# Two mixture-of-experts layers on one core: rows sent unscaled, scaling and Silu moved into the first experts, a merge without GpSimd

## The chip, the cores and the metric

The kernel runs on one core of a Trainium2 chip. The metric is the device time of one execution in microseconds; the number given for a kernel is the median of several executions. The engines are called PE (TensorE), DVE (VectorE), ACT (ScalarE), POOL (GpSimd) and SP (SyncE, which only issues DMAs here).

## What is computed

Two layers of the same shape over x of 32 x 256 x 128 (8192 tokens of 128 features), all in float32. Each layer does

```
xn = layernorm(x)                       # over the 128 features, eps 1e-5
s  = mixer(xn)                          # layer 0: linear attention; layer 1: a decayed recurrence with gate
g  = silu(ffn(xn))                      # mixture of 8 experts, 128 -> 512 -> 128
x  = x + s * g
```

Layer 0's experts take one choice per token. The chosen expert normalizes its row again (mean and variance of an already normalized row, so this is a factor close to one per row, here called the ratio), applies its own gain and bias per feature, a hidden layer with Relu, and adds the row itself and a bias:

```
disp = onehot * x ; xn = (disp - mean) * rsqrt(var + 1e-5) * ln_g + ln_b
y = disp + relu(xn @ W1 + b1) @ W2 + b2
```

Layer 1's experts take two choices per token (softmax over the two best router logits), with Gelu and no norm of their own. 

## The kernel before, in words

The 8192 tokens are 64 tiles of 128 (NT = 64), worked in groups of 4 tiles (G = 16 groups) or pairs of groups (PAIRS = 8, 8 tiles each). SBUF keeps X (the residual), XN (the normed rows), S (the mixer's output). PSUM is used by bank numbers written out in the code. Every engine's order of work is written out by hand; engines meet through counting semaphores, and five barriers (L248: each engine drains and waits for all five) cut the program into stages. `hold` (L243) is a wait followed by a semaphore increment, used in loops whose counter is a register.

**Attention (to barrier 1).** ACT normalizes rows (L918) with scales that DVE makes per batch of groups (`BATCHES`, `variances` L1161, `scales` L1185; ACT's Sqrt in `root` L912). PE turns the group (L604), makes router logits (L620) and the projections (L641). DVE chooses the expert per pair (`choose` L1207), counts (`count` L1223) and writes slot numbers (`slots` L1235). POOL's `pool_dispatch` (L499) multiplies a group of XN by the ratio into one of two STAGE buffers (L509), copies two tag columns beside it (L511) and writes each tile's rows to DRAM (`disp`) at their slots by an indirect DMA (L518), four per group. The slots of groups 2p and 2p+1 come out of pair p. In the same stage ACT makes decay matrices TOEP (L960), POOL cuts them to triangles (`cut_heads` L523) and DVE adds a diagonal (L1503). The tables that say which expert a tile of 256 slots belongs to are made in `tiles` (L1253); SP waits for them, loads the first weights, and after the barrier the first rows.

**First experts (to barrier 2).** 39 tiles of 256 rows, software pipelined: at step t PE turns tile t+1 (L731), multiplies tile t by W1 (L740) and tile t-1 by W2 (L750). DVE reads the row's token number into DST (L1546), copies turned rows out of PSUM with gain and bias (L1573), and adds the bias of the experts' output (L1595), for which it copies it first (L1583). ACT applies Relu (L1019). POOL writes y to DRAM by token number (L450). SP loads rows and weights four tiles ahead (L396).

**Merge (to barrier 3).** Eight pairs. SP fetches y (L491) into two buffers; POOL adds XN (L546); ACT applies Silu (L880); DVE multiplies by S (L1281); POOL adds X (L550); DVE takes moments (L1289) and the small variance operations (L1127 to 1146); ACT takes the root (L884); DVE inverts (L1294) and applies mean and scale (L1302); ACT copies the result to XN (L888) and the turned rows out of PSUM (L891); PE turns (L575) and makes the router logits of layer 1 (L583); DVE adds the router bias (L1309) and chooses, first for 48 tiles (L1339).

**Recurrence (to barrier 4).** Sixteen groups. DVE forms token differences and four mixes (L1661, L1669), PE projects (L790), ACT copies k, v and r (L1066), POOL forms the products of k and v for heads 0 to 11 (L1910, three operations per group) and DVE those of 12 to 15 (L1710), PE multiplies with TOEP (L811, L812), DVE multiplies by r (L1685) and sums (L1691), ACT squares (L1078), and so on to the gate (L1731). POOL also sends layer 1's rows in this stage (`pool_send` L412): per group SP copies XN to STAGE by DMA (L358), POOL copies slot numbers and tags (L424, L425), waits for its copies and the DMA, and issues eight indirect DMAs (L430).

**Second experts (to barrier 5) and combine.** As the first experts, 71 tiles with Gelu, and a final pass over x.

Within `act_recurrence`'s loop body the order is `keep_kvr` (g+1), `squares` (g-1), `roots` (g-1), `keep_s` (g-2), and on. The end of `pool_dispatch` and the experts' store wait for all their DMAs, and the barrier follows.

```
for b in range(3, len(BATCHES)):        # L474, DVE attention body: later batches of scales
    if g == ROOT_AFTER[b] + 1: scales(b)
```

## Time and profile before

| | us |
|---|---|
| median of 3 executions | 1087.01 (1086.47 to 1088.29) |
| the profiled execution | 1081.98 |
| its span, first to last instruction | 1080.2 |
| PE busy | 867.6 (80%) |
| DVE busy | 712.7 (66%) |
| POOL busy | 575.6 (53%) |
| ACT busy | 458.2 (42%) |
| mean granted PE clock | 0.896 |

```profile
PE   3788985999994059579999999994999999999800
DVE  5588695444441598899999999994344444444358
ACT  4467631444442374214343444442444444444355
POOL 3257574345553751256787888874355555555500
PEclk9899997999998555689999999997999999999955
```

Each digit is a fortieth of the span (27 us) and the busy tenths of the engine in it; PEclk is the granted PE clock in tenths of full speed (10 is 2.4 GHz, 5 is 1.2). The stages of the text above are, in slices, about 0 to 6, 7 to 12, 13 to 15, 16 to 27, 28 to 37 and 38 to 39.

### The profile page before, as it was taken

The page shows a single profiled execution, that of the slowest core. Times are in us where ns is not written, and L with a number is a line of the kernel's source. Part 1 is how long each engine was busy: PE and PEld are TensorE (multiplying, and loading weights), DVE is VectorE, ACT ScalarE, POOL GpSimd, SP SyncE. Part 2 cuts the span into 40 slices and gives each one's busy share as a digit, 9 for nine tenths or more (in the row PEclk, how much of TensorE's full clock was granted, in tenths as well). Part 3 has the DMA queues.
Part 4 walks back from the last instruction along what each step waited for, and adds up shares of the span by engine and source line. Part 5 has one row for each costly group of instructions (what it writes and reads, how often), then busy time and mean ns, then how long its engine had stood idle before and what let it go on. Part 6 is the DMA issues. An engine that isn't in the chain of part 4 may idle for free.

```text
span 1080.2 us, 21146 instructions
## 1 busy us (share of the span) xinstructions
PE 867.6 (80%) x5592; PEld 788.8 (73%) x5592; DVE 712.7 (66%) x1863; ACT 458.2 (42%) x960; POOL 575.6 (53%) x582
## 2 busy tenths in 40 slices
PE   3788985999994059579999999994999999999800
PEld 2677874989994049368888888883999999999800
DVE  5588695444441598899999999994344444444358
ACT  4467631444442374214343444442444444444355
POOL 3257574345553751256787888874355555555500
PEclk9899997999998555689999999997999999999955
DMA  7901014667771310111121111133566777776478
GB/s 200 404 31 36 26 46 147 168 201 215 210 209 56 107 39 1 59 40 40 60 69 54 64 59 64 44 96 101 166 208 209 211 216 210 210 210 200 133 214 258
DMA packets 174839, 142.86 MB, mean 132 GB/s; under 512 B 14638, under 2 KB 150540, under 8 KB 173516
## 3 DMA queue, kind: packets, MB, share of 16 engines
q1 hardware_dynamic: 161612, 115.13, 36.2%
q0 software_dynamic: 13184, 27.22, 7.3%
q8 instruction: 19, 0.31, 0.1%
q14 instruction: 24, 0.20, 0.1%
HBM read 90.80 MB, written 43.11 MB: 124 GB/s over the span
## 4 chain that ended last, share of the span: by engine, by line
PE 44%; POOL 17%; DVE 16%; issue 12%; DMA 4%; ACT 3%; POOLq 2%; DVEq 1%; SPq 0%; ACTq 0%
PE PS L750 17%; PE PS L740 17%; POOL disp L430 9%; POOL XN L1910 5%; PE PS L731 2%; PE PS L647 2%; DMA ybuf<-ARENA,DST 2%; POOLq L250 1%; POOL disp L518 1%; PE PS L583 1%; DVE ARENA L1669 1%; DMA ARENA<-ybuf 1%; DVE ARENA L1158 1%; DVE ARENA L1289 1%; DVE ARENA L1302 1%
## 5 line engine op out<-in xcount | busy, mean ns | idle before, releaser
L450 POOL DMA_INDIRECT ybuf<-ARENA,DST x220 | 212.9, 968 | 233.5 <-DVE ARENA L1595 197.7
L1019 ACT ACTIVATE ARENA<-PS,ARENA 128x256 f32<-128x256 f32 x440 | 172.3, 474 | 250.3 <-PE PS L740 213.2
L750 PEld LDWEIGHTS PS<-XN,ARENA 128*128 128x128 f32 x1760 | 213.5, 192 | 5.8
L750 PE MATMUL PS<-XN,ARENA 128*128 128x128 f32 x1760 | 214.2, 275 | 0.0
L740 PE MATMUL PS<-ARENA,XN 128*128 128x256 f32 x880 | 210.9, 383 | 2.6 <-DVE ARENA L1576 1.2
L740 PEld LDWEIGHTS PS<-ARENA,XN 128*128 128x128 f32 x880 | 160.2, 192 | 21.7 <-issue 2.5
L811 PE MATMUL PS<-XN,TOEP 128*128 128x256 f32 x512 | 154.7, 384 | 6.5 <-DVE ARENA L1685 6.5
L430 POOL DMA_INDIRECT disp<-STAGE,POS_ST x128 | 128.9, 1007 | 51.1 <-issue 36.0
L1910 POOL TENSOR_TENSOR XN<-ARENA 128x1024 f32<-128x1024 f32 x48 | 93.7, 1984 | 52.7 <-ACT ARENA L1066 52.2
L812 PEld LDWEIGHTS PS<-XN,TOEP 128*128 128x128 f32 x512 | 98.1, 192 | 13.6
L518 POOL DMA_INDIRECT disp<-STAGE,POS x64 | 64.1, 1002 | 73.9 <-DVE POS L1251 57.3
L812 PE MATMUL PS<-XN,TOEP 128*128 128x128 f32 x512 | 99.1, 275 | 0.0
L1595 DVE TENSOR_TENSOR ARENA<-PS,ARENA 128x256 f32<-128x256 f32 x110 | 46.6, 424 | 77.4 <-PE PS L750 77.4
L811 PEld LDWEIGHTS PS<-XN,TOEP 128*128 128x128 f32 x512 | 78.6, 194 | 7.5 <-issue 7.5
L1565 DVE COPY ARENA<-COLS 128x4 f32 x110 | 21.9, 199 | 65.3 <-issue 62.1
L790 PE MATMUL PS<-WT,ARENA 128*128 128x128 f32 x384 | 48.6, 285 | 17.1 <-DVE XN L1710 8.9
L575 PE MATMUL PS<-IDENT,ARENA 128*128 128x128 f32 x64 | 15.7, 427 | 57.0 <-DVE ARENA L1302 57.0
L790 PEld LDWEIGHTS PS<-WT,ARENA 128*128 128x128 f32 x384 | 45.7, 198 | 21.6 <-issue 12.3
L1066 ACT ACTIVATE ARENA<-PS 128x512 f32<-128x512 f32 x48 | 25.2, 598 | 70.6 <-PE PS L790 70.6
L575 PEld LDWEIGHTS PS<-IDENT,ARENA 128*128 128x128 f32 x64 | 12.7, 226 | 58.1 <-DVE ARENA L1302 58.0
L731 PE MATMUL PS<-IDENT,ARENA 128*128 128x128 f32 x220 | 43.0, 279 | 12.8 <-DMA ARENA<-disp 12.8
L1669 DVE SCALAR_TENSOR_TENSOR ARENA<-ARENA,COLS 128x512 f32<-128x512 f32 x64 | 48.4, 818 | 2.3 <-DVE S L1393 0.9
(237 smaller groups left out, 1465.5 us busy)
## 6 DMA issues: line engine op xcount, KB each, us to landing
XN<-in_L_ffn_w SPq DMA_DIRECT2D x142, 256.0 KB
XN<-in_L_ffn_W SPq DMA_DIRECT2D x78, 256.0 KB
ARENA<-disp SPq DMA_DIRECT2D x110, 130.0 KB, 2.6
disp<-XN SPq DMA_DIRECT2D x10, 1040.0 KB, 15.4
ARENA<-ybuf SPq DMA_DIRECT2D x32, 256.0 KB, 4.4
X<-in_L_attn_x SPq DMA_DIRECT2D x16, 256.0 KB, 4.0
ARENA<-ybuf SPq DMA_DIRECT2D x8, 512.0 KB, 4.1
ARENA<-XN SPq DMA_DIRECT2D x16, 256.0 KB, 2.3
```

The costliest lines, as they stand in the source:

```text
L430: pool.indirect_dma_start(out=disp[la], out_offset=bass.IndirectOffsetOnAxis(ap=POS_ST[par][:, i, j:j + 1], axis=0), in_=STAGE[par][:, j, ...
L450: pool.indirect_dma_start(out=ybuf, out_offset=bass.IndirectOffsetOnAxis(ap=DST[:, q, h:h + 1], axis=0), in_=F_Y[q % 2][:, h, :], in_offse ...
L518: pool.indirect_dma_start(out=disp[0], out_offset=bass.IndirectOffsetOnAxis(ap=POS[:, 0, g * GT + j:g * GT + j + 1], axis=0), in_=STAGE[pa ...
L731: last = pe.transpose(PS[:, par, h * P:(h + 1) * P], F_D[q][:, h, 0:D], IDENT[:])
L740: last = pe.matmul(PS[:, 2 + 2 * par + c // 2, (c % 2) * SLOT:(c % 2 + 1) * SLOT], F_W1[q][:, c * P:(c + 1) * P], F_X[par], start=True, st ...
L750: last = pe.matmul(PS[:, 6 + par, h * D:(h + 1) * D], F_H[par][:, c, h * P:(h + 1) * P], F_W2[q][:, c, :], start=(c == 0), stop=(c == FC - 1))
L790: last = pe.matmul(PS[:, 1 + i, j * D:(j + 1) * D], R_MIX[:, i, j * P:(j + 1) * P], WT[:, i, :], start=True, stop=True)
L811: pe.matmul(pv, TOEP[:, 4 * c + h, 0:P], kv, start=True, stop=False)
L812: last = pe.matmul(pv[:, 1::2, :], TOEP[:, 4 * c + h, P:2 * P], kv[:, 0::2, :], start=False, stop=True)
L1019: last = nc.scalar.activation(F_H[par][:, c, :], PS[:, 2 + 2 * par + c // 2, (c % 2) * SLOT:(c % 2 + 1) * SLOT], func, bias=F_PAR[par][:, ...
L1669: last = v.scalar_tensor_tensor(out=R_MIX[:, i, :].rearrange("p (s t) -> p s t", s=2), in0=R_XX.rearrange("p (s t) -> p s t", s=2), scalar ...
L1910: pool.tensor_tensor(KV[par].rearrange("p (a m n) -> p a m n", n=HN, m=HN)[:, of_heads, :, :], k.unsqueeze(2).to_broadcast([P, HEADS, HN, ...
```

## The change

- XN and the tags become one array XN_ROWS of 130 columns per tile; indirect DMAs of both layers send from it directly. STAGE, POS_ST, POOL's multiplication and the DMA copies go. The ratio is written into the second tag column and travels with the row.
- Start of attention: other orders on PE, ACT and DVE; one memset moves from POOL to DVE, another to the head of POOL's list. Decays, cuts and diagonals come two groups earlier (DVE's use at g = 8 to 11); `tiles` is split and comes at g = 15.
- First experts: ACT scales the rows (F_Z) before PE turns them; DVE adds row and bias (F_U) instead of copying the bias; ACT applies Silu to y before POOL stores it. SP loads rows 0 and 1 before the barrier, the others after it.
- Merge: written out without loops. All eight fetches are issued at once (each waits for the fourth before it to land), into eight buffers; POOL has no work; DVE gates, adds, takes moments and makes scale and shift; ACT writes the normed rows to XN.
- Recurrence: POOL's part is written out; `squares` goes ahead of `keep_kvr`, and at the end ahead of `keep_s`. SP loads the first rows of the second experts before the barrier.

The diff, cut to its core:

```diff
-        XN = sb("XN", [P, NT, D])
+        XN_ROWS = sb("XN_ROWS", [P, NT, ROW])
+        XN, TAG = XN_ROWS[:, :, 0:D], XN_ROWS[:, :, D:ROW]
...
             def send(g):                               # pool_dispatch
                 pool.wait_ge(N0.xn_made, g + 1)
                 pool.wait_ge(N0.rs_made, batch_of(g) + 1)
-                pool.tensor_tensor(STAGE[par][:, :, 0:D], XN[:, g * GT:(g + 1) * GT, :],
-                                   N_SM[:, RATIO, g * GT:(g + 1) * GT].unsqueeze(2).to_broadcast([P, GT, D]), ALU.mult)
-                pool.tensor_copy(STAGE[par][:, :, D:ROW], TAG[:, g * GT:(g + 1) * GT, :]).then_inc(D0.staged, 1)
                 pool.wait_ge(N0.pos_made, g // 2 + 1)
+                for tile in range(g * GT, (g + 1) * GT):
+                    pool.indirect_dma_start(
+                        out=disp[0], out_offset=bass.IndirectOffsetOnAxis(ap=POS[:, 0, tile:tile + 1], axis=0),
+                        in_=XN_ROWS[:, tile, :], in_offset=None).then_inc(sent[g % 2], 16)
...
-                if 6 <= g < 14:
-                    cut_heads(range(2 * (g - 6), 2 * (g - 5)))
+                if 4 <= g < 12:
+                    cut_heads(range(2 * (g - 4), 2 * (g - 3)))
...
+            def scale(t, q, use):                      # act_experts, layer 0
+                act.wait_ge(rows_in[q], 16 * (use + 1))
+                act.wait_ge(f.turned, t + 1)
+                for h in range(HALVES):
+                    last = nc.scalar.activation(F_Z[q % 2][:, h, :], F_D[q][:, h, 0:D], ACT.Identity,
+                                                scale=F_D[q][:, h, D + 1:D + 2])
+                last.then_inc(E0.scaled, 1)
+            def silu(t, q):
+                act.wait_ge(E0.summed, t + CREDIT + 1)
+                nc.scalar.activation(F_Y[q % 2], F_Y[q % 2], ACT.Silu).then_inc(f.y_kept, 1)
+            def both(t, q, use):
+                scale(t + 2, (q + 2) % WB, use + (q + 2) // WB)
+                hidden(t, q)
+                silu(t - 1, (q - 1) % WB)
...
+                if la == 0:                            # out_bias, DVE
+                    hold(v, E0.summed, t + 1)
+                    v.tensor_tensor(F_U[par], F_D[q][:, :, 0:D], b2.to_broadcast([P, HALVES, D]), ALU.add
+                                    ).then_inc(f.b2_made, 1)
...
             def body(t, q, use):                       # load, SP, layer 0
-                hold(sp, f.xf_made, t + CREDIT - WB + 1)
+                hold(sp, E0.scaled, t - WB + 1)
+                hold(sp, f.b2_made, t - WB + 1)
...
+            for i in range(PAIRS):                     # sp_fetch_pairs
+                if i >= YB:
+                    sp.wait_ge(got[i % YB], 16 * (i // YB))
+                sp.dma_start(M_Y[i], rows[:, i * PT:(i + 1) * PT, :]).then_inc(got[i % YB], 16)
...
+            def apply(i):                              # act_merge
+                act.wait_ge(s.rs_made, i + 1)
+                for j in range(PT):
+                    last = nc.scalar.activation(XN[:, i * PT + j, :], X[:, i * PT + j, :], ACT.Identity,
+                                                scale=M_SM[i % 4][:, 7, j:j + 1], bias=M_SM[i % 4][:, 8, j:j + 1])
+                last.then_inc(s.xn_made, 1)
+            root(0)
+            for i in range(1, PAIRS):
+                apply(i - 1)
+                if i >= 2:
+                    keep(i - 2)
+                root(i)
+            apply(PAIRS - 1)
+            keep(PAIRS - 2)
+            keep(PAIRS - 1)
...
+            for i in range(PAIRS + 1):                 # dve_merge
+                if i < PAIRS:
+                    gate(i)                            # M_Y[i] *= S
+                if i > 0:
+                    inverses(i - 1)
+                if i < PAIRS:
+                    add(i)                             # X = M_Y[i] + X
+                if i > 0:
+                    shifts(i - 1)
+                if i < PAIRS:
+                    moments(i)
+                if i > 2:
+                    logits(i - 3)
...
             turn(0)                                    # pe_linear_attention
-            turn(1)
             pe.wait_ge(cols_kept, 1)
             logits(0)
+            turn(1)
+            turn(2)
+            logits(1)
             pe.wait_ge(wa_in, WA_PARAMS)
             project(0)
-            logits(1)
-            for g in range(2, LEAD):
-                turn(g)
-                logits(g)
+            logits(2)
+            turn(3)
+            logits(3)
...
+                if g == G - 1:                         # dve_linear_attention, body
+                    begins()
                 divide(g)
+                if g == G - 1:
+                    tiles()
...
+            for s in (D0.sent0, D0.sent1):             # SP, before barrier 1
+                sp.wait_ge(s, 16 * GT * G // 2)
+            load_rows(sp, 0, 0, 0)
+            first_weights(sp, 0, 0)
+            load_rows(sp, 0, 1, 1)
+            barrier(sp, 1)
+            first_weights(sp, 0, 1)
+            for t in range(2, WB):
+                load_rows(sp, 0, t, t)
                 first_weights(sp, 0, t)
...
+            for g in range(G):                         # POOL, recurrence
+                if g + 1 < G:
+                    kv_products(g + 1, (g + 1) % 2)
+                if g == 0:
+                    pool.wait_ge(slots_made, 1)
+                send(g)
```

## Rows read from the trace of the kernel before

**Rows 1.** Stages: bounds, us; busy PE, PEld, DVE, ACT, POOL; clock; DMA; GB/s:
```profile
0.00:183.60 183.60, 139.42 (x840) 120.98 (x840) 128.73 (x388) 95.92 (x218) 96.71 (x138) 0.93 0.37 129
183.60:348.50 164.90, 148.09 (x1014) 138.53 (x1014) 70.92 (x273) 61.09 (x156) 75.50 (x78) 0.96 0.62 174
348.50:435.50 87.00, 41.49 (x192) 40.52 (x192) 68.42 (x222) 41.27 (x44) 38.59 (x16) 0.50 0.17 49
435.50:749.30 313.80, 270.73 (x1700) 237.40 (x1700) 285.19 (x388) 118.41 (x176) 227.32 (x208) 0.95 0.19 61
```
**Rows 2.** Chain of waits at stage ends (start us, us, what):
```profile
174.56 3.67 DMA disp<-STAGE,POS
178.32 5.30 POOLq L250
...
348.54 4.20 DMA ARENA<-ybuf
...
749.72 4.36 DMA ARENA<-disp
```
**Rows 3.** Timeline of DVE, attention (start, us, instruction, [idle before <-releaser]):
```profile
42.68 0.46 DVE L1457 TENSOR_TENSOR ARENA<-PS,BLOCK 128x288 f32<-128x288 f32 x1 [9.99 <-PE PS L659]
...
57.59 1.75 DVE L1176 TENSOR_TENSOR ARENA<-ARENA 128x16 f32<-128x16 f32 x1
```
**Rows 4.** Timeline of ACT, start of attention:
```profile
30.85 1.65 ACT L921 ACTIVATE XN<-X,ARENA 128x128 f32<-128x128 f32 x4 [3.69 <-DVE ARENA L1192]
```
**Rows 5.** Groups of POOL, 42 to 183 us (busy, mean ns | idle before):
```profile
L518 POOL DMA_INDIRECT disp<-STAGE,POS x64 | 64.1, 1002 | 73.9 <-DVE POS L1251 57.3 <-issue 15.5 <-POOL STAGE L511 0.8
L509 POOL TENSOR_TENSOR STAGE<-XN,ARENA 128x512 f32<-128x512 f32 x15 | 15.8, 1052 | 0.3
```
**Rows 6.** Timeline of PE, end of attention:
```profile
173.52 2.29 PE L668 MATMUL PS<-ARENA 128*128 128x144 f32 x8 [4.62 <-DVE ARENA L1457]
```
**Rows 7.** All ACT instructions of the first experts, 184 to 342 us:
```profile
L1019 ACT ACTIVATE ARENA<-PS,ARENA 128x256 f32<-128x256 f32 x156 | 61.1, 474 | 92.1 <-PE PS L740 87.5 <-issue 4.6
```
**Rows 8.** Timeline of DVE, one tile of the first experts:
```profile
270.18 0.17 DVE L1546 CAST DST<-ARENA 128x2 uint32<-128x2 f32 x1 [0.18 <-DMA ybuf<-ARENA,DST]
270.39 0.54 DVE L1573 TENSOR_SCALAR ARENA<-PS,ARENA 128x256 f32<-128x256 f32 x1
```
**Rows 9.** Timeline of PE, the same tiles:
```profile
267.84 1.89 PE L740 MATMUL PS<-ARENA,XN 128*128 128x256 f32 x8
...
271.57 1.89 PE L740 MATMUL PS<-ARENA,XN 128*128 128x256 f32 x8
```
**Rows 10.** Timeline of DVE, the merge:
```profile
386.50 0.59 DVE L1302 TENSOR_SCALAR ARENA<-X,ARENA 128x128 f32<-128x128 f32 x2
387.01 1.21 DVE L1281 TENSOR_TENSOR ARENA<-ARENA,S 128x1024 f32<-128x1024 f32 x1
388.15 1.63 DVE L1289 BATCH_NORM_STATS2 ARENA<-X 128x6 f32 x8
...
427.14 0.55 DVE L1359 TENSOR_REDUCE MX<-S 128x48 f32<-128x384 f32 x1
```
**Rows 11.** Groups of ACT instructions, the merge:
```profile
L891 ACT ACTIVATE ARENA<-PS 128x1024 f32<-128x1024 f32 x8 | 8.1, 1013 | 5.5 <-PE PS L575 5.5
L880 ACT ACT_TABLE_LOAD x6 | 7.7, 1283 | 14.6 <-ACTq L873 14.3 <-issue 0.3
```
**Rows 12.** Timeline of PE, the merge (router logits of one pair):
```profile
405.41 3.42 PE L583 MATMUL PS<-GWT,ARENA 128*128 128x8 f32 x16
```
**Rows 13.** Groups of POOL instructions in 510 to 717 us, the recurrence:
```profile
L430 POOL DMA_INDIRECT disp<-STAGE,POS_ST x96 | 97.7, 1018 | 37.0 <-issue 25.6 <-POOL STAGE L425 11.4
L1910 POOL TENSOR_TENSOR XN<-ARENA 128x1024 f32<-128x1024 f32 x37 | 71.1, 1954 | 1.2 <-ACT ARENA L1066 0.7
```
**Rows 14.** The one DVE group that waits in the same stretch:
```profile
L1697 DVE TENSOR_REDUCE ARENA<-ARENA 128x64 f32<-128x512 f32 x13 | 8.9, 686 | 12.4 <-ACT ARENA L1078 12.4
```
**Rows 15.** Timeline of DVE, last group of the recurrence:
```profile
740.88 0.69 DVE L1697 TENSOR_REDUCE ARENA<-ARENA 128x64 f32<-128x512 f32 x1 [2.48 <-ACT ARENA L1078]
```

422 lines of the change are left out of this document (158 added, 264 removed).

## The prediction

> **What bounds the kernel now.** I read the page's 40 slices first, then cut the span at the five barriers. PE is full in the two expert stages and not in the others, so the stages have to be read one by one. [rows 1] gives the four that the change touches: attention with the first router 183.6 us, first experts 164.9, merge 87.0, recurrence with the second dispatch 313.8. The second experts and the combine are left as they are.
>
> The chain of waits then says what ends each stage. Attention ends with the last dispatch write landing, 3.67 us, and POOL's drain of 5.30 before the barrier; the merge opens with a fetch of 4.20; the second experts open with a fetch of rows of 4.36 that PE sits out [rows 2]. In between, attention is a chain through all four engines, the first experts are PE's, the merge is a relay in which PE runs at 0.50 of its clock, and in the recurrence POOL works without a gap: 12 groups in 207 us are 17.25 us each, and it waits for another engine 0.7 us in all [rows 13].
>
> **Attention: 15 us.** (a) The opening. DVE now chooses experts before it scales the third batch; so ACT waits 3.69 for the normalization that feeds the fourth transposition [rows 4], and DVE has been idle 9.99 when the first group's mask comes at 42.68 [rows 3]. The new order scales first, runs turn(2) and its logits ahead of the first exponentials, and takes one memset from POOL. Followed at today's durations: the second batch's scales are ready at about 12; ACT normalizes two groups (1.65 each, [rows 4]) and copies two turned ones by 18; root and scales of the third batch by 19, so normalize(3) starts there instead of at 30.85. PE, still at its low clock, projects group 0 until 23, turns group 3 until 26, does the logits until 28.6, projects group 1 in 4.4 and sums in 1: first mask at about 34.5, 8 us earlier. The TAIL memset now ahead of the constants delays them by 2; PE's first use of them waits for a parameter load that lands later: nothing, at worst 1. (b) The staging operations go. Sixteen POOL multiplications of 1.05 [rows 5] also hit DVE: an addition of 16 elements took 1.75 [rows 3], where such operations take 0.17 [rows 8]. Some five such hits lie in the chain, 1 to 1.5 each; I take 4 of their 6 us. (c) From the sixth pair's slots on, POOL is saturated: 16 writes at 1.27 (1.00 and the issue gap of 0.3, rows 5) are 20.3. Three stagings of 1.2 and three pairs of head cuts of 0.5 leave that tail: 4.9. (d) The cuts move two groups earlier, as do DVE's uses of them; at g = 11 DVE waits for a cut behind a send not yet done: 1.2 back. (e) The tile table leaves DVE's path to the last mask (PE waits 4.62 for it, [rows 6]), so DVE and ACT end no later than POOL. 8 + 4 + 4.9 - 1.2 is 15.7; I take 15. Lower end 9 (another cover appears in (a)), upper 19.
>
> **Opening of the first experts: 1 us.** SP fetches rows 0 and 1 before the barrier, so the landing of rows hides in POOL's drain. But ACT must scale tile 2 before its first Relu, and rows 2 are now issued only behind the weights of tile 1: of some 3 us only 1 is left.
>
> **First experts, steady: -1.5 us.** A tile takes 3.73 on PE (271.57 less 267.84, [rows 9]). ACT spends 61.1/39 = 1.57 on Relu [rows 7]. It gets two scalings (1.65 for four, [rows 4], so 0.83) and a Silu over 128x256 (one such ACTIVATE is 0.47, [rows 7]): 2.87 of 3.73, so PE hides it. DVE swaps a 128x128 bias copy for an addition over 128x256, some 0.2 more (estimated from the 0.54 of that size, [rows 8]); rows 8 show its input ready at 270.93, 0.64 before PE wants it. What is near the edge is the y buffer's loop: Silu stands between the sum and POOL's store, some 0.6, and DVE already waits 0.18 for a landed store before it may overwrite DST [rows 8]. 0.6 eats the 0.64. I charge 1 for the stage, and 0.6 for the last tile, which has no cover. SP holds a row buffer until the bias addition has read it, about 1.3 later, with four buffers: hidden; without that cover it costs a tile's landing.
>
> **Merge: 22 us.** POOL's two additions per pair, 8 Silus and the table switches (six to Silu, 1.283 each, [rows 11], as many back) go. DVE gates (1.2), adds (1.2), takes moments (1.6; [rows 10]) and the small variance chain, about 1: 5.5 with waits. ACT applies scale and bias to eight tiles (3.2, from rows 4) and keeps a turned pair (1.0, [rows 11]). Because a root stands behind apply and keep on ACT, and the next shift behind the root on DVE, the period is shift 0.2, apply 3.2, keep 1.0, root 0.3, inverse 0.2, add 1.2 = 6.1, more than either engine's own. From the barrier: fetch 4.2, first pair 5.0, to the first shift 2.7, six periods 36.6 = 48.5; then apply(6) and PE's turn(6) 5.2, logits of the sixth pair 3.4 [rows 12], the choice over 48 tiles 7.1 (eleven operations of 0.55, the first in rows 10, and three small), 0.6 for the last logits: 64.8 against 87.0. The eight fetches are issued at once, but each has to land within 6.1, and one takes 4.2 with latency: hidden after the first. Bounds: 17, if each pair takes 0.6 more; 26, at DVE's own 5.5.
>
> Two tiles on DVE take 0.59 overlapped, about 0.26 each; on ACT 0.39. The page ScalarE: Activation LUTs of the Trainium skill (Rules for kernel authors) says to use VectorE, not ScalarE, for additions and multiplications. Per tile the rows agree. By the rule the move loses 64 x 0.13 = 8 us and the merge would gain 14; I keep 22, because left on DVE the eight would add 2.1 to its 5.5 and make a period of 7.6.
>
> **Recurrence: 13 us, and 3.5 at its end.** POOL loses the two copies (0.3) and the wait behind them, 11.4/12 = 0.95 [rows 13]: 17.25 falls to 16.0, perhaps 16.3 with issue. DVE is next: its only wait is 12.4/13 = 0.95 for ACT's squares [rows 14], and squares now go ahead of the copies that held them; 17.25 - 0.95 = 16.3. So the period is about 16.4, and 13 groups give 11. At the end the square no longer stands behind keep_s: 2.48 of wait [rows 15] become about 0.5, 2 us. The wait for rows (4.36, [rows 2], stretched by the bias load issued ahead of it) overlaps the barrier: 3.5. XN is now read in pieces of 512 B at a stride of 520; its loads have a group's time: nothing, at worst 0.5.
>
> **Sum.** 15 + 1 - 1.5 + 22 + 13 + 3.5 = 53. The profiled execution took 1081.98 with a span of 1080.2, so 1029; the median of the runs is 5.0 above it, and with that the forecast is 1034.
>
> **Rivals.** (1) The recurrence does not follow POOL. PE and DVE were within 1 us of the period, and a new wait (POOL for v_kept, PE for mixes) may hold 17.2. For: DVE is busy 285 of 313.8 [rows 1]. Against: its one wait has a named cause. The 11 are lost: 1045. (2) The Silu loop binds. Where Silu waits for a whole Relu batch of 1.57, DST comes 2 us late every four tiles, of which 0.64 is covered: 0.35 x 39 = 13.5, so 1048. For: the 0.18 already seen. Against: ACT is free when the sum comes. (3) Slower: ACT's tables in the first experts. Relu, Identity and Silu alternate in every tile; if one switch each way were needed as in the merge (1.283 each), ACT would need 2.87 + 2.57 = 5.44 and bind: 1.71 x 39 = 67, so 1101. It decides from 3.73 per tile on, so one switch per tile would not. Against: 156 Relus after a stage of exponentials needed no load [rows 7]. The same page (Table sets) puts relu, copy and identity into every set; by that rule one load in all, and the trace agrees as far as Relu beside Exp goes. (4) The attention stage does not do what it says: the early order is held by a load or a cold PE, and only the tail's 5 remain: 1044.
>
> **How the numbers follow.** Forecast 0.58, rivals (1) 0.14, (2) 0.12, (3) 0.04, (4) 0.12. Half the remaining doubt is in sizes: with every term at its better end (19, 2, 0, 26, 17) the time is about 1022; with attention 9, merge 17 and recurrence 6 about 1053, and two rivals together reach 1060. I give 1020 to 1058. About 0.2% is what a measurement of this kernel can tell from no change; only (3) is on the slow side: faster 0.95, same 0.01, slower 0.04.
>
> **What would show it.** First mask near 34.5; POOL's last dispatch some 15 earlier and no multiplication on it; one table load in the first experts and PE at 3.73 per tile; merge 65 long with a period near 6, ACT's root behind apply; kv products 16.4 apart, L1697's successor without its wait; PE's first turn of the second experts about 1 us behind the barrier. It is wrong if ACT shows switches in the first experts, if PE shows gaps there before L740, or if the recurrence keeps 17.2.

## The result and the profile after

The changed kernel takes 1030.78 us, median of 4 runs (1027.66 to 1032.38), against 1087.10 (1086.47 to 1088.29, 4 runs): a ratio of 0.9477, 95% interval 0.9453 to 0.9501. The forecast was 1034 in a range of 1020 to 1058. The profiled execution took 1031.03 with a span of 1029.0, against 1081.98 and 1080.2 before: 51.2 us of span, where the sum had 53. The median fell by more, 56.3: before, it lay 5.0 above the profiled execution, after, 0.25 below it.

The windows of the changed kernel, cut at its own barriers, in the columns of [rows 1] and in the same order of stages:

```profile
0.00:166.00 166.00, 136.43 (x840) 118.28 (x840) 119.14 (x389) 95.75 (x218) 74.00 (x104) 0.94 0.39 134
166.00:330.30 164.30, 149.09 (x1014) 138.63 (x1014) 77.66 (x273) 103.71 (x274) 74.65 (x78) 0.96 0.62 184
330.30:393.60 63.30, 41.46 (x192) 40.52 (x192) 48.91 (x174) 35.02 (x81) 0.00 (x0) 0.50 0.26 67
393.60:701.00 307.40, 271.08 (x1700) 238.35 (x1700) 285.32 (x387) 118.67 (x176) 220.49 (x176) 0.94 0.16 50
```

Beside [rows 1]: attention is 17.6 shorter, the first experts 0.6, the merge 23.7, the recurrence 6.4. PE's busy time is the same in every stage within 3 us. PE, the busiest engine, has 866.9 us of work where it had 867.6, so what was gained is PE's idle time.

For comparing kernels I cut at events that every trace shows: PE's first hidden layer of either expert stage, SP's first fetch of y behind barriers 2 and 5, and SP's first load of XN behind barrier 3. In us, from the profiled execution of each kernel (the experiments are told below):

```
                 to hidden  first   merge  recurrence  second  combine
                 of tile 0  experts        + rows      experts
before             188.6    159.9   87.2    319.6      276.0    48.8
changed            169.0    161.3   63.4    309.4      276.7    49.2
r_squares_back     165.4    162.2   63.1    318.6      277.3    49.2
r_pool_copies      169.4    162.2   63.3    310.3      278.3    48.9
r_pool_full        165.3    161.6   63.3    310.4      278.1    48.7
r_mixes_first      165.3    162.1   63.1    303.4      276.6    49.0
s_rows_late        172.5    162.0   63.4    313.5      276.9    48.8
m_apply_dve        165.7    160.2   71.6    309.5      276.6    48.8
m_gate_pool        165.6    162.0   75.2    307.9      277.5    49.2
a_old_order        176.3    162.6   63.1    310.0      278.3    48.0
a_pool_staging     178.5    162.4   63.2    310.1      277.0    47.6
f_tables           165.5    214.5   63.3    310.3      279.0    48.4
best               168.8    161.9   63.2    303.7      277.1    48.5
b_squares_only     192.8    160.3   87.1    322.6      276.1    49.4
```

The first column has two values for one and the same code: 165.3 to 165.7 in six of the profiles (r_squares_back, r_pool_full, r_mixes_first, m_apply_dve, m_gate_pool, f_tables), 169.0 and 169.4 in two (the changed kernel, r_pool_copies). The windows show a difference in the granted clock. The stretch 60 to 80 us, first of the changed kernel, then of r_squares_back, whose code is the same there:

```profile
60.00:80.00 20.00, 18.96 (x125) 17.00 (x124) 14.96 (x43) 13.47 (x33) 8.59 (x11) 0.91 0.09 28
```
```profile
60.00:80.00 20.00, 18.54 (x131) 16.89 (x132) 16.65 (x46) 14.98 (x39) 10.05 (x12) 1.00 0.11 35
```

PE does less in as many us (125 matmuls against 131) at a granted clock of 0.91: for a part of the stretch it had the lower of its two levels, 1.2 GHz. The 40 to 60 us before, it had been busy 17.25 of 20 at 1.00. The changed kernel has 0.91 or 0.92 also in the two windows that follow, to 120 us; r_squares_back has 1.00 in both. Where the low stretches lie differs too: m_apply_dve, m_gate_pool and f_tables have 0.83 or 0.84 in 80 to 100 and are early all the same. Over 20 to 140 us the mean clock is 0.96 or 0.97 in the six early profiles and 0.94 in the two late ones; the clock goes with the time, and that it is the whole cause was not tested. The kernel before has two values as well, 188.6 here and 192.8 in b_squares_only, which has its code in this stage (clock 0.93 and 0.90). So a term of attention is read to 4 us from one profile. Where the code is the same, the merge agrees within 0.3, the first experts and the recurrence within 2.4, the second experts within 3.

In the recurrence POOL now waits for ACT, and DVE for PE. Groups of the changed kernel in 462 to 665 us (12 groups):

```profile
L1859 POOL DMA_INDIRECT disp<-XN_ROWS,POS x97 | 96.6, 996 | 27.8 <-issue 27.6
L1851 POOL TENSOR_TENSOR XN<-ARENA 128x1024 f32<-128x1024 f32 x36 | 69.1, 1945 | 10.1 <-ACT ARENA L997 10.1
...
L1617 DVE TENSOR_TENSOR ARENA<-PS,ARENA 128x1024 f32<-128x1024 f32 x24 | 29.3, 1220 | 6.1 <-PE PS L723 6.1
...
L1629 DVE TENSOR_REDUCE ARENA<-ARENA 128x64 f32<-128x512 f32 x12 | 8.1, 676 | 0.0
```

POOL's wait behind its copies [rows 13] is gone, and it sits 10.1 us at ACT's copies (L997) instead. The wait for the square [rows 14] is gone too (L1629: 0.0), and DVE sits 6.1 us at PE's chunk (L723), a wait that [rows 14] did not have. DVE's mixes, whose starts give the period:

```profile
444.70 2.74 DVE L1601 SCALAR_TENSOR_TENSOR ARENA<-ARENA,COLS 128x512 f32<-128x512 f32 x4
...
596.15 2.74 DVE L1601 SCALAR_TENSOR_TENSOR ARENA<-ARENA,COLS 128x512 f32<-128x512 f32 x4
```

Nine groups in 151.45 are 16.83 each, against 17.26 before by the same count and 16.4 forecast. One turn of the loop, on DVE and on PE:

```profile
528.77 2.74 DVE L1601 SCALAR_TENSOR_TENSOR ARENA<-ARENA,COLS 128x512 f32<-128x512 f32 x4
...
537.52 1.23 DVE L1617 TENSOR_TENSOR ARENA<-PS,ARENA 128x1024 f32<-128x1024 f32 x1 [0.77 <-PE PS L723]
```
```profile
531.95 2.92 PE L701 MATMUL PS<-WT,ARENA 128*128 128x128 f32 x24 [0.66 <-DVE ARENA L1601]
534.70 0.60 PE L722 MATMUL PS<-XN,TOEP 128*128 128x256 f32 x2
```

PE waits 0.66 for the mixes, projects for 2.9, does its third chunk (from 534.70), and DVE, which has meanwhile worked off its two earlier products, waits 0.77 for it. The mixes of the next group stand behind that product. That is a ring; each of the two engines has about 16.2 of work in it (PE is busy 195.2 and DVE 194.2 us in the 12 groups from 462.06 to 664.24), and the waits make it 16.8.

### The profile page after: what moved, and what is told of

The parts are those of the page before. It is cut to its first block, busy times and chain, and to the rows that moved or that the text cites. A ratio compares the mean times of both kernels' runs of the same rounds, so it can differ in the third digit from the quotient of the medians.

```text
span 1029.0 us, 20776 instructions
## 1 busy us (share of the span) xinstructions
PE 866.9 (84%) x5592; PEld 788.1 (77%) x5592; DVE 691.9 (67%) x1816; ACT 494.6 (48%) x1115; POOL 505.1 (49%) x500
## 4 chain that ended last, share of the span: by engine, by line
PE 37%; DVE 16%; issue 7%; ACT 3%; DMA 3%; SPq 1%; DVEq 1%; POOLq 0%; POOL 0%; ACTq 0%; PEldq 0%
PE PS L661 12%; PE PS L651 12%; PE PS L701 4%; DVE ARENA L1601 4%; PE PS L722 4%; PE PS L723 2%; DVE XN L1642 2%; ACT XN_ROWS L793 2%; PE PS L642 1%; DVE B L1617 1%; DMA ARENA<-ybuf 1%; DMA ybuf<-ARENA,DST 1%; DVE WA L1663 1%; PE PS L492 1%; DVE X L1214 1%
## 5 line engine op out<-in xcount | busy, mean ns | idle before, releaser
L400 POOL DMA_INDIRECT ybuf<-ARENA,DST x220 | 210.6, 957 | 232.8 <-DVE ARENA L1526 120.7
L1859 POOL DMA_INDIRECT disp<-XN_ROWS,POS x128 | 126.8, 991 | 38.4 <-issue 36.5
L723 PEld LDWEIGHTS PS<-XN,TOEP 128*128 128x128 f32 x512 | 98.5, 192 | 13.6
L454 POOL DMA_INDIRECT disp<-XN_ROWS,POS x64 | 63.4, 990 | 83.8 <-DVE POS L1178 66.9
L723 PE MATMUL PS<-XN,TOEP 128*128 128x128 f32 x512 | 99.2, 276 | 0.0
L701 PEld LDWEIGHTS PS<-WT,ARENA 128*128 128x128 f32 x384 | 46.3, 199 | 21.2 <-issue 12.6
L1526 DVE TENSOR_TENSOR ARENA<-PS,ARENA 128x256 f32<-128x256 f32 x71 | 30.1, 424 | 45.5 <-PE PS L661 45.4
L997 ACT ACTIVATE ARENA<-PS 128x512 f32<-128x512 f32 x48 | 25.3, 598 | 61.7 <-PE PS L701 61.6
L642 PE MATMUL PS<-IDENT,ARENA 128*128 128x128 f32 x220 | 43.1, 280 | 9.8 <-ACT ARENA L920 8.4
L1617 DVE TENSOR_TENSOR ARENA<-PS,ARENA 128x1024 f32<-128x1024 f32 x32 | 39.1, 1221 | 9.4 <-PE PS L723 9.2
L483 PE MATMUL PS<-IDENT,XN_ROWS 128*128 128x128 f32 x64 | 15.7, 426 | 33.8 <-ACT XN_ROWS L793 33.8
```

The lines of the kernel that those rows point to most:

```text
L400: pool.indirect_dma_start(out=ybuf, out_offset=bass.IndirectOffsetOnAxis(ap=DST[:, q, h:h + 1], axis=0), in_=F_Y[q % 2][:, h, :], in_offse ...
L454: pool.indirect_dma_start(out=disp[0], out_offset=bass.IndirectOffsetOnAxis(ap=POS[:, 0, tile:tile + 1], axis=0), in_=XN_ROWS[:, tile, :], ...
L642: last = pe.transpose(PS[:, par, h * P:(h + 1) * P], rows[:, h, :], IDENT[:])
L701: last = pe.matmul(PS[:, 1 + i, j * D:(j + 1) * D], R_MIX[:, i, j * P:(j + 1) * P], WT[:, i, :], start=True, stop=True)
L723: last = pe.matmul(pv[:, 1::2, :], TOEP[:, 4 * c + h, P:2 * P], kv[:, 0::2, :], start=False, stop=True)
L1859: pool.indirect_dma_start(out=disp[1], out_offset=bass.IndirectOffsetOnAxis(ap=POS[:, i, tile:tile + 1], axis=0), in_=XN_ROWS[:, tile, :], ...
```

## The experiments

Eleven start from the changed kernel, the last from the kernel before. The kernel before had 1088.6 beside the first four, 1084.9 beside the next four, 1086.0 beside the next three and 1087.6 beside the last. Below, "the changed kernel" is 1030.8, measured beside 1087.1. A difference of two medians is therefore good to a few us; "by the ratios" means the difference of the two ratios to the kernel before, times 1087.

**r_squares_back: the square behind the copies again.**

```diff
-                if has[1]:
-                    squares(g - 1, 1 - par)
                 if has[2]:
                     keep_kvr(g + 1, 1 - par)
+                if has[1]:
+                    squares(g - 1, 1 - par)
...
```

> The changed kernel with ACT's square put back behind the copies of k, v and r in the recurrence, and behind keep_s at its end. The changed kernel's time was 1030.8. Theory A (the sum of the prediction: the square's wait of 0.95 per group was a second bound of the period): 0.95 x 13 + 2 = 14 slower, 1045. Theory B (the period of 16.85 is set by a ring: DVE's mixes, PE's projection, PE's third chunk, DVE's third product; DVE already sits 0.5 per group waiting for the third chunk, idle time that a wait for the square, which stands ahead of it on DVE, would only take over): 0.45 x 13 + 2 = 8 slower, 1039.

Measured: 1036.65 (1036.01 to 1037.84), ratio to the kernel before 0.9537 (0.9503 to 0.957). In the stage table the recurrence is 9.2 longer. The mixes start at 459.48 and 649.98, eleven groups apart: 17.32 each, 0.49 above the changed kernel. The group that waits, in 461 to 660 us:

```profile
L1628 DVE TENSOR_REDUCE ARENA<-ARENA 128x64 f32<-128x512 f32 x12 | 8.2, 686 | 11.7 <-ACT ARENA L1009 11.7
```

The wait is 0.98 per group, but it costs only 0.49: the rest was there already, as the wait for the third chunk (6.1 in 12 groups in the changed kernel, 0.0 here). Theory B by the period; the medians differ by 5.9, 6.5 by the ratios, where it had 8.

**r_pool_copies: more work on POOL.** Four copies per group go to buffers that nobody reads.

```diff
             def send(g):
+                for n in range(2):
+                    pool.tensor_copy(SPARE_POS[:, n, :, g * GT:(g + 1) * GT], POS[:, :, g * GT:(g + 1) * GT])
+                    pool.tensor_copy(SPARE_TAG[:, n, g * GT:(g + 1) * GT, :], TAG[:, g * GT:(g + 1) * GT, :])
                 for tile in range(g * GT, (g + 1) * GT):
```

> The changed kernel with four small copies of slot numbers and tags per group put on POOL ahead of its sends in the recurrence (they go to spare buffers, and nothing waits for them); each had 0.18 in the kernel before, so 0.74 per group. Theory A (the period follows POOL, as the prediction took it): 0.74 x 14 = 10 slower, 1041. Theory B (POOL is off the path: it waits 10.1 us in 12 groups for ACT's copies, 0.84 per group): no change, at most 2 slower, 1031 to 1033.

Measured: 1033.03 (1030.36 to 1034.24), ratio 0.9497 (0.9463 to 0.9531), not clear of the changed kernel's; the recurrence is 0.9 longer in the table, the period 16.85. POOL in 461 to 660 us:

```profile
L1853 POOL TENSOR_TENSOR XN<-ARENA 128x1024 f32<-128x1024 f32 x36 | 69.1, 1944 | 1.9 <-ACT ARENA L999 1.2
```

The copies (0.18 each) took up POOL's wait for ACT, 10.1 down to 1.9, and the period did not move. Theory B again; in the changed kernel POOL is off the path, if only by 0.8 per group.

**r_mixes_first: the ring opened.** DVE's differences and mixes go ahead of its gate, PE projects v before k, ACT's Silu goes behind the square.

```diff
-                if before:
-                    gate(g - 1, other)
                 if has[3]:
                     differences(g + 2, par)
+                    mixes(g + 2, par)
+                if before:
+                    gate(g - 1, other)
...
-                if not first:
-                    pe.wait_ge(RW.yg_made, g - 2)
...
-                for i in range(3):
+                for i in (1, 0, 2):
+                    if i == 0 and not first:
+                        pe.wait_ge(RW.yg_made, g - 2)
...
```

> The changed kernel with the recurrence's order altered: DVE forms the differences and mixes of the next group ahead of its gate (0.68) instead of behind it, PE projects v first (bank free) and waits for the gate only ahead of k, and ACT's Silu of the gate stands behind the square. Theory B (ring through the mixes): the mixes end 0.6 sooner, PE's wait of 0.58 ahead of the projection and DVE's of 0.5 ahead of the third product go, and the period falls from 16.85 to PE's and DVE's own 16.2 to 16.4: 0.45 x 13 = 6 faster, 1025. Theory A (POOL's 16.0 with its issue and waits, or some other engine's queue, sets 16.85): no change, 1031. If Silu behind the square costs a third table load per group, ACT has room for it and nothing changes.

Measured: 1023.51 (1021.56 to 1027.29, 6 runs), ratio 0.9428 (0.9401 to 0.9456). The recurrence is 6.0 shorter; the mixes start at 458.47 and 638.08, 16.33 each. In 461 to 660 us:

```profile
L1619 DVE TENSOR_TENSOR ARENA<-PS,ARENA 128x1024 f32<-128x1024 f32 x25 | 30.4, 1217 | 0.6 <-PE PS L724 0.6
```

DVE's wait for the third chunk fell from 6.1 to 0.6, and PE's for the mixes is gone. Theory B, in size too. The three moves were built together, and the run does not part them.

**s_rows_late: the first rows behind the barriers.** SP loads the rows of the first tiles behind barrier 1, and those of the second experts behind barrier 4 and the bias. Of the edit, the second part:

```diff
-            for s in (SC.sent0, SC.sent1):
-                sp.wait_ge(s, G // 2 * 16 * GT * CHOICES[1])
-            for t in range(WB):
-                load_rows(sp, 1, t, t)
             barrier(sp, 4)
             load_b2(sp, 1)
+            for t in range(WB):
+                load_rows(sp, 1, t, t)
```

> The changed kernel with the rows of the first tiles loaded behind barriers 1 and 4 (the second behind the load of the bias), as in the kernel before. The prediction's terms: 3.5 slower at the second experts and 1 slower at the first, 1035.3. Rival: the rows' wait at the first experts had been hidden behind other loads that stay, so only the 3.5 come back, 1034.3; or the early issue of the rows delays nothing and gains nothing, 1031.

Measured: 1038.66 (1032.40 to 1040.57), ratio 0.9542 (0.9501 to 0.9583). By the table 4.1 at the second experts, near the 3.5 forecast, and 3 at the first: from the end of POOL's last send to the first hidden layer it is 12.4 here and 9.4 in the changed kernel. That is more than the 1 I had given it.

**m_apply_dve: the scaling of rows back on DVE.** ACT keeps the root and the turned pair. Of the edit, DVE's part:

```diff
-                v.scalar_tensor_tensor(out=sm[:, 8, :], in0=sm[:, 0, :], scalar=-1.0, in1=sm[:, 7, :],
-                                       op0=ALU.mult, op1=ALU.mult).then_inc(s.rs_made, 1)
+                for j in range(PT):
+                    last = v.tensor_scalar(XN[:, i * PT + j, :], X[:, i * PT + j, :], sm[:, 0, j:j + 1],
+                                           sm[:, 7, j:j + 1], ALU.subtract, ALU.mult)
+                last.then_inc(s.xn_made, 1)
```

> The changed kernel with the scaling of the merge's eight tiles per pair back on DVE (its inverse and mean as two scalars), ACT keeping only root and turned pair. In the changed kernel DVE has no gap in the merge's steady part: 5.63 per pair, with ACT waiting 1.44 in each. Theory (DVE's own time is the period): 5.63 - 0.16 + 8 x 0.26 = 7.6, seven or eight periods, 14 slower, 1045. Rival, the rule of the Trainium skill, page ScalarE: Activation LUTs, Rules for kernel authors (elementwise additions and multiplications to VectorE): by it the merge would be 8 faster, 1023.

Measured: 1037.49 (1034.29 to 1039.35), ratio 0.9566 (0.9524 to 0.9607). The merge is 8.2 longer (the medians differ by 6.7, 9.7 by the ratios). DVE works without a gap; the gates of two pairs, the second two later:

```profile
349.85 1.22 DVE L1200 TENSOR_TENSOR ARENA<-ARENA,S 128x1024 f32<-128x1024 f32 x1
...
364.22 1.22 DVE L1200 TENSOR_TENSOR ARENA<-ARENA,S 128x1024 f32<-128x1024 f32 x1
```

That is 7.19 per pair, not 7.6: DVE's own work without the scaling is some 5.2, less than the 5.63 of the changed kernel. The Trainium skill's advice (page ScalarE: Activation LUTs, Rules for kernel authors: additions and multiplications to VectorE) holds here for a single tile (0.26 on DVE, 0.39 on ACT) and not for the kernel, since DVE becomes the bound.

**m_gate_pool: the gate's multiplication on POOL.**

```diff
-                if i < PAIRS:
-                    gate(i)
...
             barrier(pool, 2)
+            for i in range(PAIRS):
+                pool.wait_ge(got[i % YB], 16 * (i // YB + 1))
+                pool.tensor_tensor(M_Y[i], M_Y[i], pair(S, i), ALU.mult).then_inc(CB[0].post_steps, 1)
```

> The changed kernel with the merge's multiplication by the gate (1.22 on DVE per pair) moved to POOL, which is idle in this stage. Theory A (DVE's own time is the period, and POOL does not disturb it): DVE 4.4, ACT 3.2 + 1.0 + 0.2 = 4.4, so the period falls from 5.63 to about 4.5 and the merge is 8 shorter, 1023. Theory B (POOL and DVE hold each other up, as where DVE's four mixes took 7.3 instead of 2.74 beside POOL's products in the opening of the recurrence): DVE loses about what POOL works, 2.4 per pair in the merge of before, against 1.22 saved: up to 8 slower, 1039. The opening is longer by 1.2 in both, since POOL is slower than DVE.

Measured: 1039.54 (1037.73 to 1043.70), ratio 0.9587 (0.9542 to 0.9632); the merge is 11.8 longer. POOL, in 331 to 400 us, did its eight in one go, since the y rows land together; and DVE beside it:

```profile
L1835 POOL TENSOR_TENSOR ARENA<-ARENA,S 128x1024 f32<-128x1024 f32 x8 | 19.4, 2462 | 12.1 <-DMA ARENA<-ybuf 12.1
```
```profile
334.40 3.27 DVE L1210 TENSOR_TENSOR X<-ARENA,X 128x1024 f32<-128x1024 f32 x1 [18.64 <-POOL ARENA L1835]
337.71 1.65 DVE L1216 BATCH_NORM_STATS2 ARENA<-X 128x6 f32<-128x128 f32 x8
...
339.91 2.31 DVE L1063 TENSOR_TENSOR ARENA<-ARENA 128x8 f32<-128x8 f32 x1
342.25 2.26 DVE L1067 SCALAR_TENSOR_TENSOR ARENA<-ARENA 128x8 f32<-128x8 f32 x1
...
346.85 2.27 DVE L1077 TENSOR_SCALAR ARENA<-ARENA 128x8 f32<-128x8 f32 x1
```

Four of the seven operations of eight elements take 2.2 to 2.3 where they take 0.17 otherwise, each about one POOL multiplication (2.46); two others keep their 0.16, and the moments (1.65) are untouched. The same pattern as in [rows 3]. The page SBUF — State Buffer of the Trainium skill (Who interferes with whom) says that a DVE instruction with two SBUF inputs contends with a POOL instruction that reads SBUF; this trace agrees for L1063 and L1067. L1077, which reads one tile and was held as long, is not covered by that sentence. The whole loss lies in the first pair: its shift comes 24.8 after SP's first fetch, against 12.6 in the changed kernel. So Theory B has the kind right, not the 2.4 in every pair. Once POOL was done, the later pairs still tell something that I had not asked for:

```profile
355.89 0.20 DVE L1223 RECIPROCAL ARENA<-ARENA 128x8 f32<-128x8 f32 x1 [0.68 <-ACT ARENA L787]
...
367.15 0.20 DVE L1223 RECIPROCAL ARENA<-ARENA 128x8 f32<-128x8 f32 x1 [1.17 <-ACT ARENA L787]
```

DVE has 1.2 less to do per pair, waits that long for ACT's root, and the period is 5.63 as before (two turns lie between these lines, with a wait of 1.59 at the one left out). So 5.63 is not DVE's own time, as I had written into both expectations, but the relay of the prediction: apply, keep, root, inverse, add, shift.

**a_old_order: the old order at the start of attention.** Turns, projections, normalizations and statistics in the order of before; the cuts and the rest stay as changed. Of the edit, PE's part:

```diff
             turn(0)
+            turn(1)
             pe.wait_ge(cols_kept, 1)
             logits(0)
-            turn(1)
-            turn(2)
-            logits(1)
             pe.wait_ge(wa_in, WA_PARAMS)
             project(0)
-            logits(2)
-            turn(3)
-            logits(3)
+            logits(1)
+            for g in range(2, LEAD):
+                turn(g)
+                logits(g)
```

> The changed kernel with the opening order of PE, ACT and DVE in attention as before (turns, projections, statistics); all else of the change stays. The prediction's term: 8 slower, 1039, the first mask back from 33.3 to about 41. Rival: the 17 gained in attention came mostly from POOL having no staging and an earlier end, and the opening is made good later behind PE: 0 to 4 slower, 1031 to 1035.

Measured: 1041.59 (1040.25 to 1043.25), ratio 0.9603 (0.9564 to 0.9642): 10.8 slower, 13.7 by the ratios. The first mask, of r_squares_back (the changed kernel's code in this stage, and a clock of 1.00 from 60 to 120 us as here) and of this run:

```profile
34.26 0.46 DVE L1370 TENSOR_TENSOR ARENA<-PS,BLOCK 128x288 f32<-128x288 f32 x1 [7.44 <-PE PS L565]
```
```profile
45.21 0.46 DVE L1370 TENSOR_TENSOR ARENA<-PS,BLOCK 128x288 f32<-128x288 f32 x1 [10.75 <-PE PS L565]
```

10.95 in the opening are 10.9 at the first hidden layer (176.3 against 165.4): with the same clock behind it nothing of a late start is made good. Between executions whose clocks differ an opening does not carry over like this: f_tables, the same code, had its first mask at 29.84, 4.4 sooner than r_squares_back, and its first hidden layer at 165.5, no sooner.

**a_pool_staging: POOL's staging work put back beside the sends.** It goes to spare buffers, and the sends wait for it.

```diff
+            def stage(g):
+                pool.wait_ge(N0.xn_made, g + 1)
+                pool.wait_ge(N0.rs_made, batch_of(g) + 1)
+                pool.tensor_tensor(SPARE[g % 2][:, :, 0:D], XN[:, g * GT:(g + 1) * GT, :],
+                                   N_SM[:, RS, g * GT:(g + 1) * GT].unsqueeze(2).to_broadcast([P, GT, D]), ALU.mult)
+                pool.tensor_copy(SPARE[g % 2][:, :, D:ROW], TAG[:, g * GT:(g + 1) * GT, :]).then_inc(spared, 1)
...
```

> The changed kernel with POOL's staging work of the first dispatch put back beside it (a multiplication of a group by its inverse and a copy of the tags, into spare buffers, in the old place behind the sends of the group before, which then wait for it); the rows are still sent from where they are. The prediction's terms (b) 4 for DVE held up by it and (c) 4.9 for the end: 9 slower, 1040. Rival: DVE is not the bound of attention, and only the end counts: 5 slower, 1036. Other rival: POOL waits for the slots anyway, so the work is hidden: 1031.

Measured: 1037.82 (1033.23 to 1040.69), ratio 0.9549 (0.9502 to 0.9595): 7.0 slower in the medians (7.8 by the ratios), 9 against the higher value in the table. Terms (b) and (c) were right together, and the trace parts them. DVE's last mask comes at 160.38 against 152.84 in the changed kernel, 7.5 later; POOL's last send is issued at 168.16 against 158.65, 9.5 later. So most of it comes by way of DVE, before POOL's tail. One group on DVE, of the changed kernel (0 to 158 us) and of this one (0 to 166):

```profile
L1358 DVE TENSOR_SCALAR ARENA<-ARENA 128x512 f32<-128x512 f32 x16 | 6.7, 418 | 6.1 <-ACT ARENA L848 6.1
```
```profile
L1370 DVE TENSOR_SCALAR ARENA<-ARENA 128x512 f32<-128x512 f32 x16 | 11.5, 721 | 5.5 <-ACT ARENA L860 5.5
```

The same sixteen operations take 4.8 more beside POOL's multiplications, and in the same stretches DVE's wait for POOL's cuts grows from 1.5 to 4.4.

**r_pool_full: the old copies and their wait in the recurrence.** Two copies per group, and POOL waits for them.

```diff
             def send(g):
+                pool.tensor_copy(SPARE_POS[:, :, g * GT:(g + 1) * GT], POS[:, :, g * GT:(g + 1) * GT]).then_inc(spared, 1)
+                pool.tensor_copy(SPARE_TAG[:, g * GT:(g + 1) * GT, :], TAG[:, g * GT:(g + 1) * GT, :]).then_inc(spared, 1)
+                pool.wait_ge(spared, 2 * g + 2)
```

> The changed kernel with the whole of POOL's old staging overhead per group put back in the recurrence: two small copies (0.37) to spare buffers and the wait for them (0.95), 1.32 per group against POOL's slack of 0.84. Theory B2 (POOL is a second bound only 0.5 above the ring, so both had to be eased): POOL needs 16.85 - 0.84 + 1.32 = 17.3 per group, 0.48 x 13 = 6 slower, 1037. Rival (POOL's staging never cost anything, only the square did, as its move alone gives back 17.32 against 17.26 before): no change, 1031 to 1033.

Measured: 1029.98 (1024.95 to 1031.47), ratio 0.9482 (0.9453 to 0.951). No change, but the test missed: the pause behind the copies was 0.28, not the 0.92 to 0.95 of before, so POOL got 0.65 per group and not 1.32, less than its slack. The old pause was no plain wait for two copies, then. It was not SP's staging load either, which the same sends awaited: in the kernel before, the second copy ended at 549.81 and the send began at 550.80, while the newest such load had been issued at 545.45, and the DMAs of STAGE around it landed within 3.4. The waits of the loop, which count in registers, are left; that was not tried.

**f_tables: two table loads per tile.** One Exp of a single column behind each Silu.

```diff
                 silu(t - 1, (q - 1) % WB)
+                nc.scalar.activation(SPARE_ACT[:, q:q + 1], EPSC[:, 0:1], ACT.Exp)
```

> The changed kernel with one Exp of a single column (result not used) behind the Silu of each tile of the first experts' loop, so that ACT has to load two tables per tile, as the slower rival of the prediction supposed. By that rival's rule: ACT 2.67 per tile as measured, 2 x 1.283 for the loads and 0.25 for the Exp = 5.5 against PE's 3.73: 1.76 x 36 = 63 slower, 1094, slower than the kernel before the change. Other theory: the loads lie in ACT's idle time in part and PE's order absorbs the rest: ACT idle is 1.06 per tile, so no less than 1.76 can be lost; if Exp shares a set with Silu only one load, 4.2 per tile, 16 slower, 1047.

Measured: 1082.66 (1080.16 to 1086.20, 8 runs), ratio 0.9979 (0.996 to 0.9999). The first experts are 53 longer, not 63, since the Exp took 0.20 and successive instructions overlap by 0.1. ACT, one tile and the start of the next:

```profile
241.40 1.28 ACT L938 ACT_TABLE_LOAD   x1
242.69 0.42 ACT L938 ACTIVATE ARENA<-ARENA 128x256 f32<-128x256 f32 x1
243.13 1.28 ACT L944 ACT_TABLE_LOAD   x1
244.42 0.20 ACT L944 ACTIVATE SPARE_ACT<-EPSC 128x1 f32<-128x1 f32 x1
244.53 0.68 ACT L921 ACTIVATE ARENA<-ARENA 128x128 f32<-128x128 f32 x2
245.11 1.55 ACT L931 ACTIVATE ARENA<-PS,ARENA 128x256 f32<-128x256 f32 x4
246.68 1.28 ACT L938 ACT_TABLE_LOAD   x1
```

5.28 per tile (246.68 less 241.40) with no gap: ACT is the bound, as the slower rival had it, and it eats 51.9 of the 56.3 that the change gained. The scalings and Relus behind the Exp load nothing: they run under Exp's table as under Silu's.

**best: another order of SP's first loads, on top of r_mixes_first.**

```diff
+            first_weights(sp, 0, 0)
             for s in (D0.sent0, D0.sent1):
                 sp.wait_ge(s, 16 * GT * G // 2)
             load_rows(sp, 0, 0, 0)
-            first_weights(sp, 0, 0)
             load_rows(sp, 0, 1, 1)
             barrier(sp, 1)
+            load_rows(sp, 0, 2, 2)
             first_weights(sp, 0, 1)
...
```

> The kernel with the mixes ahead of the gate (1023.5), and with SP's order at the first experts altered: the weights of tile 0 are loaded before SP waits for the dispatch, and behind the barrier the rows of tiles 2 and 3 go ahead of the weights of tile 1. In the changed kernel ACT sat 3.6 to 4.5 at the rows of tile 2, in front of the hidden layer of tile 0. Theory: hidden(0) starts about 3 sooner, and SP is at the barrier 1 sooner, 1020. Rival: the loads are waited for in another place (weights of tile 1 late at PE), no change, 1023.5.

Measured: 1023.35 (1020.37 to 1027.45, 6 runs), ratio 0.9429 (0.9405 to 0.9452), the same as r_mixes_first. Rows 2 came earlier, but the first Relu still waited 2.11 for PE, whose first hidden layer takes 3.75 here where a later one takes 1.89: after 8.65 idle PE's granted clock was 0.50 (168.78 to 172.50). The wait for rows had been hidden behind it.

**b_squares_only: the kernel before, with the square moved alone.** The reverse of the first diff.

> The kernel before, with only ACT's square moved ahead of the copies of k, v and r in the recurrence (and ahead of keep_s at its end). The kernel before has 1087.0. Theory P (in the kernel before POOL itself binds at 17.25 per group, with no gap in the steady part, and the square's wait was slack that POOL left): the period stays, only the 2 at the end come, 1085. Theory S (the square's wait alone set the period, as the changed kernel with the square put back has 17.32 while POOL waits 1.6 per group): the period falls to about 16.85, 0.42 x 13 + 2 = 7.5 faster, 1079.5.

Measured: 1089.50 (1083.16 to 1091.12, 12 runs) against 1087.6, ratio 1.0004 (0.9987 to 1.0021). No gain, and yet for nine groups DVE's period is that of the changed kernel. The mixes on DVE; then the products of k and v on POOL and its last send:

```profile
490.40 2.74 DVE L1670 SCALAR_TENSOR_TENSOR ARENA<-ARENA,COLS 128x512 f32<-128x512 f32 x4
...
641.97 2.74 DVE L1670 SCALAR_TENSOR_TENSOR ARENA<-ARENA,COLS 128x512 f32<-128x512 f32 x4
```
```profile
513.93 5.76 POOL L1911 TENSOR_TENSOR XN<-ARENA 128x1024 f32<-128x1024 f32 x3
...
723.77 5.77 POOL L1911 TENSOR_TENSOR XN<-ARENA 128x1024 f32<-128x1024 f32 x3
...
752.70 0.97 POOL L430 DMA_INDIRECT disp<-STAGE,POS_ST  x1 [0.30 <-issue]
```

DVE turns in 16.84 (151.57 for nine), POOL in 17.49 (209.84 for twelve), and from 641.97 on DVE is slowed to 17.66 as well (712.60 at the fourth turn after). POOL's own turn had been 17.25; its copy of slot numbers (L424) takes 0.38 on average here, 0.18 before. POOL falls behind and sends its last rows 312.4 after the stage's first load, against 309.7 in the kernel before (745.46 less 435.75, by the same event). Neither theory is right whole. The square set DVE's period (S), and POOL set the stage (P): there were two bounds at 17.3, and easing either alone gains nothing.

## Why the prediction was right, point by point

**Attention, 15 forecast.** 17.6 by the windows. With r_squares_back's profile it would be 3.6 more, but the kernel before varies by as much. (a) The opening was taken as 8. The first mask came 9.4 sooner, at 33.27 (34.5 forecast) against 42.68, and a_old_order gives 10.8. (b) and (c), POOL's staging, were 8.9 and are 7.0 to 9.5, more of it through DVE and less in the tail than I had; (c)'s own figures add up to 5.1, not 4.9. (d) and (e) were not measured by themselves. Rival 4 fell.

**Opening of the first experts, 1 forecast.** 3, by s_rows_late. The step that failed is that scaling tile 2 would hold the first Relu: it stands 3.6 at the rows of tile 2, but PE's first hidden layer is no sooner done, as best showed.

**First experts, -1.5 forecast.** 159.9 became 161.3 in the table (160.2 to 162.6 in the experiments). PE keeps 3.73 per tile. ACT is as worked out, and has one table load; all its instructions in 170 to 326 us:

```profile
L930 ACT ACTIVATE ARENA<-PS,ARENA 128x256 f32<-128x256 f32 x156 | 61.0, 473 | 13.2 <-PE PS L651 9.6 <-issue 2.4 <-DVE ARENA L1487 1.0
L920 ACT ACTIVATE ARENA<-ARENA 128x128 f32<-128x128 f32 x74 | 25.5, 392 | 7.7 <-DMA ARENA<-disp 6.5
L937 ACT ACTIVATE ARENA<-ARENA 128x256 f32<-128x256 f32 x39 | 16.2, 417 | 27.8 <-DVE ARENA L1524 27.8
L937 ACT ACT_TABLE_LOAD x1 | 1.3, 1283 | 0.0
```

(61.0 + 16.2)/39 and twice 0.39 for the scalings of a tile, less some overlap, are 2.7 of 3.73. The y buffer's loop did tighten: DVE waits for a landed store 9.0 us in 13 tiles, and PE's waits in 170 to 326 us come to 1.1. Rival 2 fell. Rival 3 fell for its premise alone: its price was tested and is real, 53 us.

**Merge, 22 forecast.** 23.8. The mechanism was right, a relay with ACT's root behind apply and keep, and m_gate_pool shows it. One turn, from shift to shift, of the changed kernel, ACT and then DVE:

```profile
359.45 3.19 ACT L793 ACTIVATE XN_ROWS<-X,ARENA 128x128 f32<-128x128 f32 x8 [1.44 <-DVE ARENA L1232]
362.54 1.00 ACT L801 ACTIVATE ARENA<-PS 128x1024 f32<-128x1024 f32 x1
363.44 0.20 ACT L787 ACTIVATE ARENA<-ARENA 128x8 f32<-128x8 f32 x1
```
```profile
363.67 0.20 DVE L1227 RECIPROCAL ARENA<-ARENA 128x8 f32<-128x8 f32 x1
363.79 1.18 DVE L1214 TENSOR_TENSOR X<-ARENA,X 128x1024 f32<-128x1024 f32 x1
364.88 0.16 DVE L1232 SCALAR_TENSOR_TENSOR ARENA<-ARENA 128x8 f32<-128x8 f32 x1
```

The term that was mis-sized is the period, 6.1 against 5.63: I added durations, and successive instructions of an engine start about 0.1 before the one ahead ends (3.09, 0.90, 0.23, 0.12, 1.09, 0.20 from start to start). Six periods at 6.1 are 2.8 too many, yet the stage is only 1.4 below the 64.8 of the sum: to the first shift it took 12.6 instead of 11.9, and the other 0.7 was not followed. The price of leaving the scaling on DVE was also high, 7.6 against 7.19.

**Recurrence, 13 and 3.5 forecast.** 10.2 together. The rows' load is 4.1. Of the rest, 13 groups at 0.43 are 5.6, not 11; the end of the square's wait is about 2; and the opening is 1.1 longer, 37.5 from the first load of XN to the first product (431.20 less 393.67) against 36.4 before: PE waits 4.48 for its first load of XN where it waited 3.07, and sixteen such loads land in 2.7 at the median instead of 2.3. XN now lies in pieces of 512 B, which I had at "nothing, at worst 0.5"; the stride was not changed by itself. The step that failed is "So the period is about 16.4": I subtracted each engine's wait from the period and took the larger rest, but not the ring between the two engines that remain, in which PE's projection stands between DVE's mixes and the chunk that DVE's next product needs. Rival 1 named it (a new wait, PE for mixes) and put it too high, at the whole 11 us. The premise that POOL bound the kernel before was right, as b_squares_only shows, and so was that the square had to go too.

All terms together: 1.8 too little in the merge, 4 to 7 too little in attention and its end, 6 too much in the recurrence. The good hit of the sum owes something to errors of both signs. The 5.0 that the forecast added, for the distance of the median from the profiled execution, was gone after the change: the terms alone gave 1029 for the profiled execution, 2 below the 1031.03 measured, while the forecast median came out 3 above.

## What to carry to other kernels

Where two engines wait equally long in every period, neither wait alone can be gained: both have to go, and then the ring between the remaining engines has to be followed hop by hop, from start to start and not by adding durations. Here opening that ring by another order, mixes ahead of the gate with two moves that go with it on PE and ACT, gave another 7.3 us (1023.51, a ratio of 0.9428 to the kernel before). Work taken off POOL can free DVE too (a_pool_staging), and work moved to POOL was paid for by DVE (m_gate_pool). Before functions alternate on ACT in an inner loop, count table loads, for two per tile cost here nearly all that the change had gained.

## What had not been expected

- The granted clock in attention: the same code had from 0.83 to 1.00 in the windows from 60 to 120 us, and the first experts began 4 us later in the profiles whose mean over 20 to 140 us was 0.94 than in those with 0.96 or 0.97.
- POOL's multiplication of 128x1024 holds some DVE operations of eight elements for 2.2 to 2.3 us each, so that four small ones cost more than the multiplication that was moved.
- Exp and Silu lie in different tables (two loads of 1.283 per alternation), while Relu, Identity and Silu alternated 39 times with one load in all.
